# Two graph-attention layers on one core: half of layer 1's transposed x taken from quadrants, and the loads at the start reordered

### What does this kernel compute?

```python
def _gat_layer(x, W, adj):
    proj = x @ W
    Wh, Ws = jnp.split(proj, 2, axis=-1)
    scores = Wh @ Ws.T
    a = jax.nn.softmax(scores, axis=-1) * adj
    out = a @ Wh
    out = out + x
    return jax.nn.leaky_relu(out, NEG_SLOPE)

h = x
for l in range(2):
    h = _gat_layer(h, W[l], adj)
return _layernorm(x + h, axis=-1)
```

### What does the change do?

Of x's tiles in layer 1, the last eight are no longer transposed by TensorE. Eight DMAs load them as quadrants, in runs of 256 bytes, into the still unused `probsT`, and VectorE transposes them into `yT`, where the keys' two parts are read from. Layer 2's weights are loaded in runs of 256 bytes, not 128, and VectorE's transposes of them take apart the even and odd rows (four of half size where there were two). At the start, the loads are issued in the order: first half of x in two parts, quadrants of x, weights of layer 2, masks 0 and 1, second half of x. GpSimd waits for that last load before it splits the first tile of y. At the end of layer 1, both first masks of layer 2 are loaded behind the last tile's moves; before, one was issued ahead of them. In VectorE's and ScalarE's order the second store of y comes before the keys of pairs 6 and 7.

```diff
-    BY_PE = [list(range(U)), list(range(U - 1, U))]
+    BY_PE = [list(range(U // 2)), list(range(U - 1, U))]
...
-    w1_dram = W[1].rearrange("(n r) (j q c) -> q r j n c", r=BLK, q=A, c=BLK)
+    x0_quads_dram = x.rearrange("(n r) (q c) -> q r n c", r=BLK, q=A)
+    w1_dram = W[1].rearrange("(n r) (h q c) -> q r h n c", r=BLK, q=A, c=2 * BLK)
...
+        x0_quads = [probsT[:, 2 * i:2 * i + 2, :].rearrange("p j n -> p (j n)") for i in range(2)]
...
         def x_blocks(l, u):
-            return K * (u + 1)
+            return K * (u // 2 - 1) if l == 0 else K * (u + 1)
...
             load_x(1)
+            for i in range(2):
+                first = A * (T // 2 + 4 * i)
+                for q in range(A):
+                    sp.dma_start(x0_quads[i][q * BLK:(q + 1) * BLK, :].rearrange("r (n c) -> r n c", c=2 * BLK),
+                                 x0_quads_dram[q][:, first:first + 4 * A, :]).then_inc(x_quads_loaded[i], 16)
+            sp.dma_start(w_raw[:, 1, :, 0:D], w_dram[1][:, :, 0:D]).then_inc(w_loaded[1], 16)
+            for q in range(A):
+                sp.dma_start(moved[q * BLK:(q + 1) * BLK, 1, 0:2, :].rearrange("r h (n c) -> r h n c", c=2 * BLK),
+                             w1_dram[q]).then_inc(w1_quads_loaded, 16)
+            load_adj(0, 0)
+            load_adj(1, 1)
             load_x(2)
-            sp.dma_start(w_raw[:, 1, :, 0:D], w_dram[1][:, :, 0:D]).then_inc(w_loaded[1], 16)
-            load_adj(0, 0)
-            for q in range(A):
-                sp.dma_start(moved[q * BLK:(q + 1) * BLK, 1, 0:2, :].rearrange("r h (m n c) -> r (h m) n c", m=K, c=BLK),
-                             w1_dram[q]).then_inc(w1_quads_loaded, 16)
-            load_adj(1, 1)
...
                             load_x_quads(U - 2, x_quads)
-                        load_adj(s + 2 - T, s % 2)
+                            load_adj(0, 0)
+                            load_adj(1, 1)
...
             split_wa(1)
+            pool.wait_ge(x_loaded[2], 16)
             for l in range(L):
                 split_y(l, 0, 0)
...
 # ScalarE
-                    act.wait_ge(w1_blocks_ready, h + 1)
+                    act.wait_ge(w1_blocks_ready, K * (h + 1))
...
             wh_round(0, 2)
+            store_y(0, 1)
             keys_round(0, 6)
             keys_round(0, 7)
-            store_y(0, 1)
...
 # VectorE
-                nc.vector.transpose(wT_raw(1, h), moved[:, 1, h, :]).then_inc(w1_blocks_ready, 1)
+                for m in range(K):
+                    nc.vector.transpose(wT_raw(1, h)[:, m * D:(m + 1) * D].rearrange("p (n r) -> p n r", r=BLK),
+                                        moved[:, 1, h, :].rearrange("p (n r m) -> p m n r", r=BLK, m=K)[:, m, :, :]
+                                        ).then_inc(w1_blocks_ready, 1)
...
+            def transpose_x0(i):
+                dve.wait_ge(x_quads_loaded[i], 16 * A)
+                for e in range(K):
+                    transpose_x(0, x0_quads[i], yT[:, T // 2 + 4 * i:T // 2 + 4 * i + 4, :, :], e)
...
             keys_rest(0, 3)
+            transpose_x0(0)
             store_y(0, 0)
             keys_rest(0, 4)
             keys_rest(0, 5)
             wh_rest(0, 2)
+            transpose_x0(1)
+            store_y(0, 1)
             keys_rest(0, 6)
             keys_rest(0, 7)
-            store_y(0, 1)
             transpose_w1(0)
             store_y(0, 2)
             transpose_w1(1)
...
 # TensorE
             queries(0, 0)
-            transpose_x(0, 4)
-            transpose_x(0, 5)
             project(0, 2)
-            transpose_x(0, 6)
-            transpose_x(0, 7)
             queries(0, 1)
```

More of the change, by code:

```diff
@@ L121, in gat_resnorm_kernel @@
         xT_ready = sem("xT_ready")
+        x_quads_loaded = [sem("x_quads_loaded0"), sem("x_quads_loaded1")]
         x_next_stored = sem("x_next_stored")
         x_quads_moved = sem("x_quads_moved")
-        x_blocks_ready = sem("x_blocks_ready")
+        x_blocks_ready = [sem("x_blocks_ready0"), sem("x_blocks_ready1")]
         keys_hi_ready = sem("keys_hi_ready")
@@ L267, in load_x_quads @@
                 if isinstance(pair, int) and pair == U - 2:
-                    sp.wait_ge(x_blocks_ready, 2 * pair - 2)
+                    sp.wait_ge(x_blocks_ready[L - 1], 2 * pair - 2)
                 elif not (isinstance(pair, int) and pair == 0):
-                    sp.wait_ge(x_blocks_ready, 2 * pair)
+                    sp.wait_ge(x_blocks_ready[L - 1], 2 * pair)
                 for q in range(A):
@@ L459, in keys_round @@
                 else:
-                    act.wait_ge(x_blocks_ready, x_blocks(l, u))
+                    act.wait_ge(x_blocks_ready[l], x_blocks(l, u))
                 if l > 0 and u == 0:
@@ L649, in await_x_quads, with transpose_x @@
                 dve.wait_ge(x_quads_moved, 16 * A * pair + 16 * A)
-            def transpose_x(quads, tiles, e):
+            def transpose_x(l, quads, tiles, e):
                 nc.vector.transpose(
@@ L655, in transpose_x @@
                     quads.rearrange("p (t a r e) -> p e t a r", a=A, r=BLK, e=K)[:, e, :, :, :]
-                ).then_inc(x_blocks_ready, 1)
+                ).then_inc(x_blocks_ready[l], 1)
+            def transpose_x0(i):
+                dve.wait_ge(x_quads_loaded[i], 16 * A)
+                for e in range(K):
+                    transpose_x(0, x0_quads[i], yT[:, T // 2 + 4 * i:T // 2 + 4 * i + 4, :, :], e)
             def m_rest(l):
@@ L815, in step @@
                     for e in range(K):
-                        transpose_x(x_quads, yT_pairs[:, pair, :, :, :], e)
+                        transpose_x(1, x_quads, yT_pairs[:, pair, :, :, :], e)
                 if last and finishing:
@@ L892, in _ @@
                     await_x_quads(U - 4)
-                    transpose_x(x_quads, yT_pairs[:, U - 4, :, :, :], 0)
+                    transpose_x(1, x_quads, yT_pairs[:, U - 4, :, :, :], 0)
                     for c in range(1, C):
@@ L896, in _ @@
                         if c == 1:
-                            transpose_x(x_quads, yT_pairs[:, U - 4, :, :, :], 1)
+                            transpose_x(1, x_quads, yT_pairs[:, U - 4, :, :, :], 1)
                     negate_max(l, T - 1, 1)
@@ L905, in _ @@
                     for e in range(K):
-                        transpose_x(x_quads_too, yT_pairs[:, U - 3, :, :, :], e)
+                        transpose_x(1, x_quads_too, yT_pairs[:, U - 3, :, :, :], e)
                     add_values(l, T - 3, 1)
@@ L915, in _ @@
                     for e in range(K):
-                        transpose_x(x_quads, yT_pairs[:, U - 2, :, :, :], e)
+                        transpose_x(1, x_quads, yT_pairs[:, U - 2, :, :, :], e)
                     keys_rest(l + 1, 6)
```

### What did one profiled run look like?

How to read it: one execution, slowest core, us unless ns; L and a number is a source line. 1 busy time by engine, 2 the same in 40 slices (tenths; PEclk the granted TensorE clock), 3 DMA queues, 4 the chain that set the end, 5 groups by cost and what they waited for, 6 DMA issues and landing times.

```text
span 419.5 us, 8118 instructions
## 1 busy us (share of the span) xinstructions
PE 412.1 (98%) x2188; PEld 356.9 (85%) x2188; DVE 339.2 (81%) x643; ACT 213.7 (51%) x507; POOL 236.5 (56%) x273
## 2 busy tenths in 40 slices
PE   8999999999999999999999999999999999999994
PEld 7988988888888888888889888888888888888894
DVE  3656998887989797989774789988898988889865
ACT  3523655555454545555543365555646464555550
POOL 2110175656565656665651026786868687777772
PEclk9999999999999999999999999999999999999998
DMA  6902866677879686766740267666676666766401
GB/s 210 279 38 70 212 204 206 190 223 220 217 187 251 198 234 185 237 175 186 215 151 2 68 195 223 200 200 210 206 212 201 212 206 198 203 191 207 129 13 38
DMA packets 46936, 75.55 MB, mean 180 GB/s; under 512 B 20672, under 2 KB 26816, under 8 KB 42816
## 3 DMA queue, kind: packets, MB, share of 16 engines
q1 hardware_dynamic: 40960, 67.14, 54.5%
q10 hardware_dynamic: 5952, 8.13, 7.5%
HBM read 38.80 MB, written 3.93 MB: 102 GB/s over the span
## 4 chain that ended last, share of the span: by engine, by line
PE 95%; POOL 2%; issue 1%; DVE 1%; POOLq 0%; DVEq 0%
PE pv L1077 26%; PE scores L1043 14%; PE scores L1044 14%; PE scores L1045 14%; PE pv L1089 13%; PE scores L1020 2%; PE scores L1022 2%; PE scores L1021 2%; PE pv L1004 2%; PE pv L1003 2%; PE pv L1002 2%; POOL probsT_lo L356 1%; PE tp L984 1%; PE tp L1093 1%; PE pv L934 0%
## 5 line engine op out<-in xcount | busy, mean ns | idle before, releaser
L356 POOL TENSOR_TENSOR probsT_lo<-probsT,probsT_hi 128x512 fp32r<-128x512 f32 x124 | 160.7, 1323 | 9.2 <-ACT probsT_hi L507 9.2
L526 ACT ACTIVATE scores<-scores,neg_max 128x512 f32<-128x512 f32 x128 | 84.4, 659 | 100.7 <-DVE neg_max L689 100.7
L1077 PE MATMUL pv<-wh,probsT_hi 128*128 128x512 f32 x496 | 117.6, 389 | 0.0
L1077 PEld LDWEIGHTS pv<-wh,probsT_hi 128*128 128x128 f32 x496 | 93.0, 188 | 19.2
L684 DVE TENSOR_REDUCE bank_max<-scores 128x1 f32<-128x512 f32 x128 | 86.7, 684 | 19.4 <-PE scores L1045 18.2
L706 DVE TENSOR_TENSOR probs<-scores,adj_sb 128x512 f32<-128x512 f32 x128 | 83.5, 686 | 22.9 <-ACT scores L526 21.6
L348 POOL TENSOR_TENSOR yT_lo<-yT,yT_hi 128x256 fp32r<-128x256 f32 x32 | 24.2, 757 | 137.1 <-ACT yT_hi L488 137.1
L1043 PE MATMUL scores<-keys_hi,yT_hi 128*128 128x512 f32 x256 | 100.0, 391 | 0.0
L1044 PE MATMUL scores<-keys_lo,yT_hi 128*128 128x512 f32 x256 | 99.9, 390 | 0.0
L1045 PE MATMUL scores<-keys_hi,yT_lo 128*128 128x512 f32 x256 | 99.6, 389 | 0.0
L723 DVE STREAM_TRANSPOSE probsT<-moved 128x512 f32<-128x512 f32 x124 | 77.0, 678 | 0.5 <-DMA moved<-probs 0.5
(11 more groups left out here) (95 smaller groups left out, 359.8 us busy)
## 6 DMA issues: line engine op xcount, KB each, us to landing
adj_sb<-in_adj_dram SPq DMA_DIRECT2D x32, 1024.0 KB, 5.7
moved<-probs SPq DMA_DIRECT2D x372, 64.0 KB, 2.5
moved<-probs ACTq DMA_DIRECT2D x124, 64.0 KB, 3.5
out_dram<-normed SPq DMA_DIRECT2D x16, 128.0 KB, 4.9
x_next<-x_all SPq DMA_DIRECT2D x7, 256.0 KB, 2.4
resid<-x_next SPq DMA_DIRECT2D x24, 64.0 KB, 2.0
x_all<-in_x_dram SPq DMA_DIRECT2D x2, 512.0 KB, 3.9
x_all<-in_x_dram SPq DMA_DIRECT2D x1, 1024.0 KB, 6.6
```

The costliest lines, as they stand in the source:

```text
L356: nc.gpsimd.tensor_tensor(probsT_lo[:, j, :], probsT[:, j, :], probsT_hi[:, j, :].bitcast(F32), ALU.subtract).then_inc(probsT_split, 1)
L526: nc.scalar.activation(scores[:, c, :], scores[:, c, :], ACT.Exp, bias=neg_max[:, b:b + 1], accum_out=bank_sum[:, b, c:c + 1]).then_inc(ex ...
L1077: mm = nc.tensor.matmul(pv[:, b, :], hi, wh[:, m, :], start=m == 0, stop=False)
```

### What were the times without the change?

| | |
|---|---|
| time, median of 3 runs | 422.58 us (421.77 to 422.79) |
| the profiled execution's own time | 421.14 us |
| its span in the profile | 419.5 us |
| TensorE matmuls busy | 412.1 us, 98% |
| VectorE / ScalarE / GpSimd busy | 339.2 / 213.7 / 236.5 us |
| moved by DMA | 75.55 MB, mean 180 GB/s |
| granted TensorE clock, mean | 0.996 of full |

### What was expected?

TensorE was taken to set the pace in the first 27 us and, through its chain, to the end. The sum was 422.58 - 1.93 + 0.4 for the possible wait = 421.05, given as 421.0 us, range 420.2 to 422.7.

### Faster or slower?

New time over old: 1.0044, so close to no change.

| | before | changed |
|---|---|---|
| median | 421.71 us (20 runs) | 423.81 us (20 runs, 421.52 to 426.37) |
| ratio | | 1.0044, 95% interval 1.003 to 1.0058 |
| profiled execution, its time / span | 421.14 / 419.5 us | 421.78 / 420.0 us |
| TensorE busy | 412.1 us | 410.7 us |
| DMA packets | 46,936 | 49,113 |

The kernel became slower by about 2.1 us. The profiled execution is one of the shortest of the changed kernel: the trace shows what happens, but not its usual size.

What follows compares the result with a forecast made beforehand.

Steps and rivals of the forecast that it cites:

- Removing sixteen transposes from TensorE gains 1.93 us: In the first 27 us, TensorE loses the transposes of x's last four pairs, 0.95 and 0.98 us: gross gain 1.93 us.
- That it lasts to the end: In the layers behind, also chained through TensorE (95% of the whole chain), the 1.93 us gain should last.
- VectorE's four new transposes fit in its idle time, with 0.6 us to spare: Between VectorE's stores of y: 2.8 us of transposes, last keys ready at about 22.0 us, last queries at about 22.6.
- Weights in longer runs and masks behind the last moves cost nothing: Weights go from 4,096 runs to 2,048; moving mask loads at the layer boundary frees no TensorE time, no gap there.
- The last load of x lands near 24.5 us: At the start, transfers ending at 22.0 us grow by 2,048 runs, an estimated 2.5 us, so x's last load lands later.
- a slack of 0.1 us: Before the first scores: GpSimd's split of y ends at 25.2 us, the scores are due at 25.3 us.
- The price of the wait: Before the first split of y, GpSimd's wait for x's last load costs nothing to about 1.5 us; 0.4 us was summed.
- The base of the sum: The whole kernel's time before the change, 422.58 us, from which the forecast's gain was subtracted.
- The prediction's strongest case for a slower kernel: At the start, x's runs go at the weights' bytes per second: scores 4.4 us late, 425 us; slower overall 0.08.

### Why was the prediction wrong?

**The main cause.** The load of x's second half, now last in the queue of loads, lands too late, and GpSimd waits for all of it before it splits the first tile of y, without which TensorE can't start the first scores. In the profiled execution the load landed at 26.66 us, and TensorE idled 2.0 us; in a second profiled one, 2.6 us. With that one wait moved to where the data is first needed, the kernel took 419.10 us, against 423.63 us for the changed kernel and 421.59 us for the one before. With the load issued ahead of the masks and the wait left alone, it took 419.57 us. The traces say the same. In every profiled execution but two, its own time is the start of the first scores plus 393.8 to 394.3 us:

| what the kernel is | first scores start | own time of that execution | difference |
|---|---|---|---|
| the kernel before | 27.24 us | 421.14 us | 393.90 us |
| the same with the weights' longer runs and the later masks | 26.66 | 420.45 | 393.79 |
| the changed kernel, first trace | 27.55 | 421.78 | 394.23 |
| the changed kernel, second trace | 28.03 | 422.30 | 394.27 |
| with nine idle matmuls in the wait | 28.36 | 422.38 | 394.02 |
| with the wait at the first use | 25.68 | 419.69 | 394.01 |
| with the load ahead of the masks | 25.12 | 419.82 | 394.70 |
| with the load held back further | 30.56 | 427.21 | 396.65 |

The seventh has a wait of 0.5 us later on, the eighth a stretch at the lower clock. So in the two traces of the changed kernel at most 0.4 us of its time arose behind the start of the first scores.

**Removing sixteen transposes from TensorE gains 1.93 us: right.** The transposes are gone, and wherever the load didn't hold TensorE up the kernel was 2.0 to 2.5 us faster than before, or 1.4 to 1.9 us faster than with the weights' longer runs and the later masks alone (420.98 us). That it lasts to the end, since TensorE sets the pace throughout, held as well.

**VectorE's four new transposes fit in its idle time, with 0.6 us to spare: right in the changed kernel, but with less to spare in others.** They took 0.66 to 0.70 us each (0.70 was forecast), and the last keys were ready at 22.15 us, where 22.0 was forecast and TensorE needed them at 22.70. With GpSimd's wait moved, they were ready only at 22.75 us, and TensorE lost 0.3 us to them. So next to the load this is the path that limits the start.

**Weights in longer runs and masks behind the last moves cost nothing: right.** These two alone, on the kernel before, took 420.98 us, ratio 0.9979. In the changed kernel's trace no wait of TensorE goes back to them.

**"The last load of x lands near 24.5 us": this is the step that failed.** The prediction took 22.0 us, where the transfers ended before the change, and added 2.5 us for 2,048 more small runs. The estimate of what small runs add (2.5 us) was fair: the bulk of the transfers ended at 24.9 us. But the prediction took the end of the bulk for the landing. Even in the kernel before, the last mask landed at about 22.6 us, 0.6 us behind the end of its bytes. In the changed kernel, behind the bulk came 1.4 us at 50 to 20 GB/s and another 0.4 us until the completion, 26.66 us in all. The forecast had GpSimd's split of y end at 25.2 us and the scores due at 25.3, a slack of 0.1 us, so of the 2.2 us by which the load missed its forecast all but 0.1 went onto TensorE's path. The price of the wait was put at 0.4 us with 1.5 us as its bound, for which no working is given, and it was 2.0 us in one of the shortest executions.

**The base of the sum hid part of the miss.** It is 422.58 us, the median of 3 runs; over 20 runs the kernel before has 421.71 us. On that base the same terms give 420.2 us, and the miss is 3.6 us instead of 2.8. The high base was luck.

**No price for the clock: the second miss.** Of 29 executions of the changed kernel, 13 had a mean granted clock of 0.991 to 0.994; their median is 424.1 us. The 12 with 0.996 or more have a median of 422.6 us, and four at 0.995 took 423.7 to 424.4 us. Of 39 executions of the kernel before, none was below 0.995. When the load was held back further, TensorE idled 5.4 us and the clock stood at 0.5 for the 4.4 us behind it, which cost 2.1 us. When TensorE was given nine idle matmuls to do during the wait, no execution was below 0.995, and the kernel took 422.41 us, 1.2 us above the one before instead of 2.0. No trace of an execution of the changed kernel with a low clock was taken, and the intervals of those two comparisons overlap, so that the clock also falls in the changed kernel itself is argued, not shown. Of the 4.5 us that the wait costs at the median, 2 to 2.6 us were seen directly as idle time. The clock is not the whole rest: the 12 executions with the high mean are still 3.5 us above the 419.10 us of the kernel with the wait moved. A later landing can be part of it, as the same loads landed at 26.66, 26.85 and, in the kernel with nine idle matmuls, 27.28 us. By the table, 422.6 us would mean scores at about 28.4 us (an estimate, 422.6 - 394.2), and that third landing gave 28.36. How the rest divides between landing and clock stays open.

**The prediction's strongest case for a slower kernel** named the right event, scores held up by the last load, but by another mechanism (runs of x moving at the weights' bytes per second, landing at 29 us, 425 us in all). While mainly the quadrants were moving, from 9.0 to 13.5 us, the rate was 210 to 220 GB/s, not 100 to 180. It needed no such slowness: the 1.8 us between the end of the bulk and the completion were enough, because the slack was 0.1 us.

### What carries over to other kernels?

When a step is moved behind a DMA, compare its reader's need with the completion, not with the end of the bulk transfer; here 1.8 us lay between them, and the forecast slack was 0.1 us. Put a semaphore wait at the first use of the data: the same loads with the wait at its place turned a loss of 2.0 us into a gain of 2.5 us. In a kernel that TensorE bounds, a gap costs more than its length if the granted clock falls behind it, so look at the clock of all executions and not only of the profiled one.

### What was not expected of the hardware?

- The tail of a series of loads: after a bulk at 190 to 470 GB/s, 1.4 us at 50 to 20 GB/s, then 0.4 us to the completion. The landing moved from 15.55 + 11.11 = 26.66 us to 15.50 + 11.35 = 26.85 us between two executions. All seven later traces have such a tail, that of the kernel with only the weights' longer runs and the later masks too (at about 23 GB/s); the trace of the kernel before ends without one, at 197 GB/s in its last slice of 0.125 us. What makes the tail stays open.
- A stretch of idleness of TensorE inside a kernel that is otherwise dense was followed by a granted clock of 0.50, with 512-column matmuls 0.43 us apart and not 0.23, until about 35 us.
- Nine matmuls of no use, put into the idle stretch, made the kernel no slower and perhaps faster (422.41 against 423.63 us, on two chips, with the kernel before at 421.21 and 421.59 us).
